# Expert matmuls of a fused attention and mixture-of-experts layer, written on four groups of 32 columns

## The diff under test

Each matmul of "m", "ga", "gb" and "my" is replaced by four, each with a quarter of the columns of the weights and the same moving operand, which write the four quarters of the output's partitions. The turning in "tx", the scores, the averages and the order of the turns stay.

```diff
+            def by_columns(out, weights, moving, **flags):
+
+                for c in range(4):
+                    of_c = slice(32 * c, 32 * (c + 1))
+                    last = pe.matmul(out[of_c, :], weights[:, of_c], moving, **flags)
+                return last
+
...
                         for h in range(2):
-                            last = pe.matmul(bank_of(part, k)[:, h * R:(h + 1) * R], w[:, at + h * P:at + (h + 1) * P], moving,
-                                             start=True, stop=True)
+                            last = by_columns(bank_of(part, k)[:, h * R:(h + 1) * R], w[:, at + h * P:at + (h + 1) * P], moving,
+                                              start=True, stop=True)
...
-                            last = pe.matmul(to[:, at:at + R], w[:, in_w:in_w + P], zT[k % 2][:, i % 2, h, :], start=(h == 0), stop=(h == 1))
+                            last = by_columns(to[:, at:at + R], w[:, in_w:in_w + P], zT[k % 2][:, i % 2, h, :], start=(h == 0), stop=(h == 1))
...
-                                last = pe.matmul(to[:, cols], sT[k % 2][:, h, i % 2, m * P:(m + 1) * P],
-                                                 w[:, IN_W3 + h * C:IN_W3 + (h + 1) * C], start=(h == 0), stop=(h == 1))
+                                last = by_columns(to[:, cols], sT[k % 2][:, h, i % 2, m * P:(m + 1) * P],
+                                                  w[:, IN_W3 + h * C:IN_W3 + (h + 1) * C], start=(h == 0), stop=(h == 1))
```

## The program it belongs to

```python
def _expert_ffn(x, w1, b1, w2, b2, wg, bg, w3, b3):      # w1, w2: 128x256; wg: 256x256; w3: 256x128
    x1 = jnp.einsum('bsh,hf->bsf', x, w1) + b1
    x2 = jnp.einsum('bsh,hf->bsf', x, w2) + b2
    z = x1 * x2
    s = jax.nn.silu(jnp.einsum('bsf,fg->bsg', z, wg) + bg)
    return jnp.einsum('bsg,gh->bsh', s, w3) + b3
...
x = x + attention(layernorm(x)) + sum over the row's two experts of probability * _expert_ffn(layernorm(x))
```

## Where the time went without the edit

| | |
|---|---|
| time, median of 3 runs | 781.68 us |
| span of the profiled execution | 788.9 us |
| TensorE matmul (PE) busy | 728.0 us, 92% |
| TensorE weight load (PEld) busy | 339.1 us, 43% |
| VectorE (DVE) busy | 674.6 us, 86% |
| ScalarE (ACT) busy | 632.4 us, 80% |
| GpSimd (POOL) busy | 586.0 us, 74% |

### One profiled run, no edit

The page is one execution under the profiler, slowest core; times in us unless marked ns, Lnnn a source line. Parts: engine busy times, 40 slices in busy tenths (PEclk is TensorE's granted clock), DMA queues, the critical chain, the costliest instruction groups (busy, mean ns, idle before and its releaser), DMA issues.

```text
span 788.9 us, 17943 instructions
## 1 busy us (share of the span) xinstructions
PE 728.0 (92%) x5853; PEld 339.1 (43%) x5853; DVE 674.6 (86%) x1962; ACT 632.4 (80%) x1374; POOL 586.0 (74%) x594
## 2 busy tenths in 40 slices
PE   7878797788999999999999999999999999998995
PEld 6632121223445454444545435453535555452225
DVE  7669898889889889898888898889988888889982
ACT  3777988879888878888888878888888887788870
POOL 4015778676998979697878888787978879698770
PEclk9997989789999999999999999999999999999798
DMA  9876122166244534232533434152234523320388
GB/s 262 282 209 220 38 70 67 33 163 178 37 120 148 146 91 101 77 111 72 152 102 112 118 111 124 26 155 99 47 116 136 154 86 99 106 66 22 76 107 169
DMA packets 58350, 90.86 MB, mean 115 GB/s; under 512 B 8961, under 2 KB 41345, under 8 KB 58257
## 3 DMA queue, kind: packets, MB, share of 16 engines
q1 hardware_dynamic: 43200, 75.21, 33.8%
q0 software_dynamic: 10784, 12.53, 7.0%
q10 hardware_dynamic: 4272, 1.98, 0.9%
HBM read 61.29 MB, written 28.06 MB: 113 GB/s over the span
## 4 chain that ended last, share of the span: by engine, by line
PE 53%; ACT 14%; POOL 13%; DVE 11%; issue 6%; DMA 2%; another core or an unknown queue 0%; DVEq 0%; SPq 0%; ACTq 0%; POOLq 0%
PE bank L996 21%; ACT U L848 7%; POOL W L693 7%; PE bank L1031 6%; DVE W L1342 6%; PE bank L1072 5%; PE bank L1011 5%; PE bank L1081 5%; PE bank L1036 4%; ACT W L869 3%; POOL W L682 2%; DVE junk_V L1334 2%; POOL weighted_y L657 2%; PE bank L920 2%; POOL sorted_x L632 2%
## 5 line engine op out<-in xcount | busy, mean ns | idle before, releaser
L1342 DVE SCALAR_TENSOR_TENSOR W<-bank,U 128x512 f32<-128x512 f32 (+1 forms) x512 | 300.7, 649 | 24.2 <-ACT U L848 18.7
L693 POOL TENSOR_TENSOR W<-W 128x1024 f32<-128x1024 f32 (+3 forms) x216 | 304.0, 1420 | 21.6 <-DVE W L1342 10.4
L996 PE MATMUL bank<-W,VS 128*10 128x512 f32 (+3 forms) x1536 | 299.7, 512 | 19.4 <-ACT W L869 8.0
L996 PE MATMUL bank<-U,usel 128*10 128x512 f32 (+3 forms) x1536 | 296.2, 510 | 0.0
L848 ACT ACTIVATE U<-bank 128x512 f32<-128x512 f32 (+1 forms) x512 | 251.5, 591 | 32.3 <-PE bank L1081 24.7
L1334 DVE TENSOR_SCALAR_CACHE_REDUCE junk_V<-bank 128x128 bf16<-128x128 f32 (+3 forms) x493 | 220.7, 493 | 50.4 <-PE bank L1072 40.6
L869 ACT ACTIVATE W<-W 128x1024 f32<-128x1024 f32 (+3 forms) x168 | 148.1, 904 | 8.5 <-POOL W L682 7.3
L682 POOL TENSOR_SCALAR_AFFINE_SELECT W<-W 128x512 f32<-128x512 f32 x127 | 81.5, 641 | 83.9 <-DVE W L1342 49.2
L1081 PE MATMUL bank<-QS,KS 48*128 48x512 bf16 (+3 forms) x768 | 133.7, 333 | 9.8 <-DVE W L1342 6.8
L840 ACT ACTIVATE junk_A<-bank 128x512 bf16<-128x512 f32 (+2 forms) x147 | 82.1, 563 | 55.6 <-PE bank L1072 46.6
L1072 PE MATMUL bank<-KS,QS 48*128 48x512 bf16 (+3 forms) x640 | 95.1, 327 | 6.3 <-DVE junk_V L1334 3.7
(11 more groups left out here) (166 smaller groups left out, 666.5 us busy)
## 6 DMA issues: line engine op xcount, KB each, us to landing
wb<-in_experts SPq DMA_DIRECT2D x39, 707.0 KB
qk_parts<-parts SPq DMA_DIRECT2D x8, 768.0 KB, 6.0
KS<-qk_parts SPq DMA_DIRECT2D x192, 32.0 KB
QS<-qk_parts SPq DMA_DIRECT2D x192, 32.0 KB
xt_all<-sorted_x SPq DMA_DIRECT2D x39, 130.0 KB
sorted_x<-xt_all SPq DMA_DIRECT2D x3, 1300.0 KB, 12.1
xn_row<-weighted_y POOLq DMA_DIRECT2D x6, 512.0 KB, 6.5
v_stationary<-vb SPq DMA_DIRECT2D x4, 640.0 KB, 5.0
```

The source lines that it names most:

```text
L693: pool.tensor_tensor(some, some, some, ALU.mult).then_inc(r_ready[n % NU], 1)
L996: last = pe.matmul(acc[32 * g:32 * g + VW, lo:HALF], usel[:, :] if of_u else VS[q % 2][:, j, :, g], (U if of_u else W)[n % NU][:, g, 0:HAL ...
L1342: vec.scalar_tensor_tensor(W[n % NU][:, g, 0:w], score(n, k), 0.0, U[n % NU][:, g, 0:w], ALU.max, ALU.mult).then_inc(w_done, 1)
```

## On the chip

Run time went down by 1.1%.

After the change the kernel takes 772.24 us (median of 4, 771.11 to 773.55) against 781.36 us of the kernel before in the same comparison: a ratio of 0.9887, 95% interval 0.9871 to 0.9903, or 9.1 us less. A second comparison of the same two kernels gave 0.9917, interval 0.9886 to 0.9948, or 7.6 us less.

The account below looks back on a forecast made before the run. TensorE, 53% of the chain that ended last, was taken to bound the attention steps in part: 12.5 and 2.5 us make 15 us saved, 8 us of it counting, less 2 us, so 6 us, to 775.5 us (766 to 787 in 8 of 10 cases).

Parts of the forecast that it names:

- That TensorE bounds the stretch, but only in part: Attention steps with the experts' turns: TensorE holds 53% of the chain that ended last, so its savings count only partly.
- 20 ns lost by each full-width record of 256 columns: Experts' 256-column matmuls: 240 ns each full-width against 220 for a wave of four; 624 records give 12.5 us of TensorE.
- 8 ns for each record of w3: Matmuls by w3, 128 columns: 118 ns a record against half of 220 for a wave; 312 records give 2.5 us.
- 2 us given back: Experts' matmuls: four times as many instructions, and weights 32 columns wide instead of the averages' 10, cost some 2 us.
- The strongest rival: w3 waves take 160 instead of 118 ns, loads not fitting: 312 waves add 13 us, about 788 us; slower overall 0.28.
- The end: Whole kernel: a gain of 6 us, to 775.5 us; faster 0.56, the same 0.16, slower 0.28.

Follow-up runs that it names:

- the second trace of before: The kernel before, unchanged, profiled once more: it spans 779.4 us, with 535.4 us in steps 36 to 180, which hold the experts' turns.

## Looking back

### Why the prediction had the direction right and the mechanism wrong

The main cause of the measured 9.1 us lies in the turns, the stretches on TensorE in which the experts' matmuls follow one another. Before, TensorE changed the division of its array between a turn's full-width matmuls and the averages behind it, which use groups of 32 columns. With the experts in the same groups that change is gone: 93 ns in the median, 7.0 us over 85 places. And the one weight load of a turn that nothing hides, its first, is 32 columns instead of 128 wide: 80 ns less, 7.6 us over all turns. In all, the turns took 13.5 us less of TensorE, and the stretch with the experts got 6.1 us shorter. Between the traces of before and after, another 3.1 us lie in the last steps, without experts, and their cause is open. With the first matmul of each turn full-width again, and all others in columns, the change came back inside the turn and the kernel took 783.56 us, more than before. With two groups of 64 columns in place of four of 32, the border to the averages stayed, 316 ns against 309 before, and the kernel took 778.36 us.

- **That TensorE bounds the stretch, but only in part.** It held. TensorE's time in the turns fell by 13.5 us, of which 6.0 came back as waits between the scores of attention and behind them; the stretch got 6.1 us shorter, 45%, where the forecast took TensorE's share of the chain that ended last, 53%.
- **20 ns lost by each full-width record of 256 columns, in entering a turn and in changing weights.** As a mean it was near: with the matmuls by w3, 15 us of TensorE were forecast and 13.5 measured. As a mechanism it failed. Changing weights inside a turn costs nothing that the columns save: 216 ns from start to start before and after. The mean of 240 ns was one long distance at each end of a turn, 320 ns behind the first record and 309 ahead of the averages, spread over eight. The mean came near because every turn of these has eight records and it was taken over a whole one. Had turns been longer, the forecast by records would have been too high in proportion.
- **8 ns for each record of w3.** Mis-sized for the same reason: 16 records at 8 ns are 128 ns a turn, and a turn ahead of averages got 211 ns shorter: 80 at the first matmul, 35 between the others and 96 at the border to the averages. The forecast looked only from the first to the last record and left the border out.
- **2 us given back by four times as many instructions and wider weights than the averages'.** It did not come: the waves stand 216 and 109 ns apart with 32 columns of weights.
- **The strongest rival, that four matmuls by w3 with their loads take 160 ns.** Refuted by the same 109 ns.
- **The end.** Forecast 6 us, to 775.5; the stretch with the experts gave 6.1, against the second trace of before, and 7.1 against the first. That 6 and 6.1 agree is luck: TensorE saved less than forecast and less of it reached the end, which together took away the 2 us that the forecast had taken off for a cost that did not come. Another 3.1 us lie in the last steps, without experts, where before had the half clock for 10.2 us and after had not. The forecast had no term for it, and it is not shown that the change causes it.

### What to carry to other kernels

Look at the border between two stages on TensorE, not only at the matmuls: each change of the array's division between full width, 64 and 32 columns cost some 93 to 114 ns here, and the load of the first matmul of a turn stands in the open in proportion to its columns, 105, 51 and 25 ns for 128, 64 and 32. So a matmul that fills the array can gain from being split into groups when its neighbour in the queue is split in just that way, and loses when one matmul of the turn stays full-width. In a loop that other engines share, expect part of TensorE's saving back as waits: 13.5 us saved became 6.1 here, and with the last matmul of each turn full-width 13.0 us added became 8.3 lost.

### What the runs showed of the hardware that was not expected

A matmul of 128 columns of weights in float32 and four of 32 columns, beside each other, keep the same distance of 216 ns at 256 moving columns, and with 128 moving columns the four are even nearer, 109 against 111.6 ns. The price of a change moves with it rather than vanishing: behind a turn of w3 that is followed by a full-width transposition, in 5 places, the border rose from 112 to 223 ns, and such a turn got only 3 ns shorter, 1888 to 1885.
